# A two-layer feature-crossing kernel: the first mini's h spread by TensorE, tile 1's layer 1 put between the minis' layers 2, and w1 loaded in one piece

**Profile.** How to read it: one execution, slowest core, us unless ns; L and a number is a source line. 1 busy time by engine, 2 the same in 40 slices (tenths; PEclk the granted TensorE clock), 3 DMA queues, 4 the chain that set the end, 5 groups by cost and what they waited for, 6 DMA issues and landing times.

```text
span 1381.6 us, 19101 instructions
## 1 busy us (share of the span) xinstructions
PE 1357.2 (98%) x6476; PEld 498.2 (36%) x6476; DVE 1187.2 (86%) x410; ACT 585.1 (42%) x1478; POOL 1191.4 (86%) x433
## 2 busy tenths in 40 slices
PE   5979999999999999999999999999999999999999
PEld 3623333333333333333333333333333333333333
DVE  5869888888888889888888888888888888888885
ACT  3434344444344344444343444444443434444422
POOL 5969889898888988898988888988989888989884
PEclk9999999999999999999999999999999999999999
DMA  7736645656545556455565455564555564555630
GB/s 230 268 84 176 183 143 141 169 141 175 163 140 158 153 145 190 144 141 163 142 169 174 131 158 159 152 174 152 140 157 151 159 181 136 146 166 145 175 69 1
DMA packets 49864, 212.14 MB, mean 154 GB/s; under 512 B 6326, under 2 KB 7606, under 8 KB 45622
## 3 DMA queue, kind: packets, MB, share of 16 engines
q1 hardware_dynamic: 44274, 203.51, 51.2%
q10 hardware_dynamic: 5572, 8.40, 2.3%
HBM read 203.49 MB, written 8.39 MB: 153 GB/s over the span
## 4 chain that ended last, share of the span: by engine, by line
PE 96%; DMA 2%; DVE 1%; ACT 1%; issue 0%; SPq 0%; ACTq 0%; DVEq 0%
PE acc_b L677 60%; PE acc_a L677 32%; PE acc_a L683 3%; DMA hrep<-h_scratch 1%; DMA hrep<-h_first_scratch 1%; DVE z L500 0%; DMA hrep<-w1t 0%; ACT h L398 0%; DVE z L517 0%; DMA h_scratch<-h 0%; DMA h_first_scratch<-h 0%; ACT operand L333 0%; DVE z L508 0%; ACT operand L346 0%; SPq L242 0%
## 5 line engine op out<-in xcount | busy, mean ns | idle before, releaser
L500 DVE TENSOR_TENSOR z<-hrep,operand 128x3072 f32<-128x3072 f32 x248 | 763.1, 3087 | 121.5 <-PE acc_b L677 59.8
L677 PE MATMUL acc_b<-z,w2s 128*64 128x512 f32 x3840 | 832.4, 594 | 5.5 <-DVE z L500 5.5
L597 POOL TENSOR_TENSOR z<-hrep,xs 128x1024 f32<-128x1024 f32 x248 | 720.2, 2928 | 96.4 <-PE acc_b L677 82.2
L333 ACT COPY operand<-xs 128x1024 f32<-128x1024 f32 x368 | 371.3, 1015 | 556.4 <-DVE z L500 307.1
L677 PEld LDWEIGHTS acc_b<-z,w2s 128*64 128x64 f32 x3840 | 295.7, 137 | 536.9 <-issue 514.1
L677 PE MATMUL acc_a<-z,w1s 128*64 128x512 f32 x1920 | 417.8, 592 | 1.6 <-DVE z L500 1.6
L500 DVE TENSOR_TENSOR z<-xs,operand 128x3072 f32<-128x3072 f32 x120 | 370.4, 3088 | 44.4 <-ACT operand L333 36.5
L597 POOL TENSOR_TENSOR z<-xs 128x1024 f32<-128x1024 f32 x120 | 349.2, 2933 | 60.3 <-PE acc_b L677 60.3
L677 PEld LDWEIGHTS acc_a<-z,w1s 128*64 128x64 f32 x1920 | 147.0, 137 | 267.0 <-issue 261.2
L364 ACT ACTIVATE h<-h 128x64 f32<-128x64 f32 x256 | 61.7, 242 | 38.5 <-issue 38.5
L398 ACT ACTIVATE h<-acc_b,bias_s 128x64 f32<-128x64 f32 x240 | 71.7, 324 | 13.5 <-PE acc_b L677 12.8
(11 more groups left out here) (45 smaller groups left out, 151.2 us busy)
## 6 DMA issues: line engine op xcount, KB each, us to landing
xs<-xp SPq DMA_DIRECT2D x248, 512.0 KB, 3.3
hrep<-h_scratch SPq DMA_DIRECT2D x31, 2048.0 KB, 13.2
h_scratch<-h ACTq DMA_DIRECT2D x62, 128.0 KB, 2.7
xs<-xp SPq DMA_DIRECT2D x16, 256.0 KB, 5.6
hrep<-h_first_scratch SPq DMA_DIRECT2D x2, 1024.0 KB, 7.9
w2s<-w SPq DMA_DIRECT2D x1, 768.0 KB, 9.6
w1s<-w SPq DMA_DIRECT2D x3, 128.0 KB, 4.3
hrep<-w1t SPq DMA_DIRECT2D x3, 128.0 KB, 5.2
```

What stands on the lines that cost most here:

```text
L333: act.copy(operand[at(s, i)[1]][:, :], xs[:, x_parity, slot, :]).then_inc(operand_ready, 1)
L500: dve.tensor_tensor(z[:, place, 0:many, :], vectors(s, i, parity, 0, many), operand[buffer][:, :].unsqueeze(1).broadcast_to((P, many, W)), ...
L597: pool.tensor_tensor(z[:, place, lo:BLK, :], vectors(s, i, parity, lo, BLK), xs[:, x_parity, slot, :].unsqueeze(1).broadcast_to((P, BLK - ...
L677: mm = pe.matmul(acc[h * FEAT:(h + 1) * FEAT, :], weights, values[:, h * T:(h + 1) * T], start=first, stop=last)
```

**Old kernel.**

- median of 3 runs: 1381.04 us (1380.92 to 1381.54)
- the profiled execution: 1383.36 us, its span 1381.6 us
- busy: TensorE / VectorE / GpSimd / ScalarE: 1357.2 / 1187.2 / 1191.4 / 585.1 us
- share of TensorE in the chain that ended last: 96%
- TensorE's busy time from 200 to 1300 us: 1100.0 of 1100 us

**Computes.**

```python
for W, b in ((W1, b1), (W2, b2)):            # x: (512, 64, 64) = batch, features, embedding
    z = (x0 * h[:, None, :, :]).reshape(b_, f0 * f0, d)       # all products of x and h
    h = relu(einsum('oc,bcd->bod', W, z) + b[None, :, None])  # 4096 products -> 64 features
    xs.append(h)
pooled = sum(concatenate(xs, axis=1), axis=2)                 # over the embedding
return pooled @ Wfc.T + bfc
```

**Modification.**

- The first mini's h no longer goes through DRAM. TensorE multiplies it by a 0/1 matrix (sel, a new 256 KB input) into two of the operand tiles, and ScalarE and VectorE copy it from there to hrep. The 8 matmuls stand before the last unit of mini 1's layer 1.
- The order becomes: layer 2 of mini 0, layer 1 of tile 1, layer 2 of mini 1, layer 1 of tile 2, layer 2 of tile 1. Mini 1's h, tile 1's h and the loads of tiles 1 and 2 move with it, and the two accumulators swap roles from tile 1 on.
- w1 and its transposed twin come as one array, in one load for each of the four parts. ScalarE's queue issues the first of them and two slots of x; SyncE's queue issued them before.
- ScalarE fills one more operand of mini 1 before the ReLU of mini 0 and no longer issues that mini's stores.

```diff
-LAYER2 = MINIS * ONE
-TILE1 = LAYER2 + MINIS * TWO
-PROLOGUE = TILE1 + ONE
+FIRST2 = MINIS * ONE
+TILE1 = FIRST2 + TWO
+SECOND2 = TILE1 + ONE
+PROLOGUE = SECOND2 + TWO
...
+LAST_SLOTS = (4, 0, 1, 2, 3, 5, 6, 7)
...
-        w1t_s = hrep[:, 1].rearrange("p c t -> p (c t)")[:, 0:(C1 + 1) * FEAT].rearrange(
-            "p (c o) -> p c o", o=FEAT)
+        w1_both = hrep[:, 1].rearrange("p c t -> p (c t)")[:, 0:(C1 + 1) * 2 * FEAT].rearrange(
+            "p (c k o) -> p c k o", k=2, o=FEAT)
...
+            return n % RING, operand_of(n)
+        def operand_of(n):
+            return (n if n < FIRST2 else n + 2) % OPERANDS
...
+        def spread(h):
+            return operand[(2, 0)[h]][:, :].rearrange("p (b t) -> p b t", t=Q)
...
                 lo, hi = W1_PARTS[part]
-                sp.dma_start(w1s[:, lo:hi, :], w1[:, lo:hi, :]).then_inc(w1_loaded[part], DMA)
-                sp.dma_start(w1t_s[:, lo:hi, :], w1t[:, lo:hi, :]).then_inc(w1_loaded[part], DMA)
+                sp.dma_start(w1_both[:, lo:hi], w1[:, lo:hi]).then_inc(w1_loaded[part], DMA)
...
-            def load_h_mini(m, stored, loaded):
-                sp.wait_ge(stored, STORE_DMAS * DMA)
-                sp.dma_start(h_mini(m).rearrange("p b t -> p (b t)"),
-                             first_dram[m].unsqueeze(1).broadcast_to((NBLK, SHARE, BLK * M))
-                             ).then_inc(loaded, DMA)
...
             load_mini(0, BLK)
-            load_mini(0, 0)
-            load_w1(0)
             load_mini(0, 1)
-            load_mini(0, BLK + 1)
...
             for slot in range(BLK + 1, SLOTS):
                 load_mini(1, slot)
+            sp.dma_start(sel_s[:, :, :], sel).then_inc(sel_loaded, DMA)
             sp.dma_start(w2s[:, 0:W2_FIRST, :], w2[:, 0:W2_FIRST, :]).then_inc(w2_loaded, DMA)
-            load_h_mini(0, h_first_stored, h_first)
             sp.dma_start(w2s[:, W2_FIRST:, :], w2[:, W2_FIRST:, :]).then_inc(w2_rest_loaded, DMA)
-            load_h_mini(1, h1_stored, h_loaded[0])
             load_slot(1, 1, BLK)
             for slot in range(BLK):
                 load_slot(1, 1, slot)
             for slot in range(BLK + 1, SLOTS):
                 load_slot(1, 1, slot)
-            for slot in range(SLOTS):
-                sp.wait_ge(zv_ready, LAYER2 + TWO + slot + 1)
-                sp.wait_ge(zg_ready, LAYER2 + TWO + slot + 1)
+            sp.wait_ge(h1_stored, STORE_DMAS * DMA)
+            sp.dma_start(h_mini(1).rearrange("p b t -> p (b t)"),
+                         mini_dram.unsqueeze(1).broadcast_to((NBLK, SHARE, BLK * M))
+                         ).then_inc(h_loaded[0], DMA)
+            for i, slot in enumerate(LAST_SLOTS):
+                sp.wait_ge(zv_ready, SECOND2 + i + 1)
+                sp.wait_ge(zg_ready, SECOND2 + i + 1)
                 load_slot(2, 0, slot)
-            load_h(1, 1, 2 * (STORE_DMAS * DMA), None)
+                if slot == BLK - 1:
+                    load_h(1, 1, 2 * (STORE_DMAS * DMA), None)
...
             def free_operand(n):
-                if not (fixed(n) and n < OPERANDS):
+                if fixed(n) and FIRST2 < n < FIRST2 + OPERANDS:
+                    act.wait_ge(h_copied_v, HALVES)
+                    act.wait_ge(h_copied_a, HALVES)
+                elif fixed(n) and n == FIRST2:
+                    act.wait_ge(zv_ready, n)
+                elif not (fixed(n) and n < OPERANDS):
                     act.wait_ge(zv_ready, n - (OPERANDS - 1))
...
-            def relu_mini(m, acc, stored):
+            def relu_mini(m, acc):
                 one = slice(m * Q, (m + 1) * Q)
                 act.wait_ge(zd_used, m + 1)
                 act.activation(h1[:, one], acc[:, one], ACT.Relu, bias=bias_s[:, 0:1]
                                ).then_inc(h1_ready, 1)
-                act.wait_ge(h1_ready, m + 1)
-                for h in range(HALVES):
-                    act.dma_start(first_rows[m, :, h * Q:(h + 1) * Q],
-                                  h1[h * FEAT:(h + 1) * FEAT, one]).then_inc(stored, DMA)
...
+            lo, hi = W1_PARTS[0]
+            act.dma_start(w1_both[:, lo:hi], w1[:, lo:hi]).then_inc(w1_loaded[0], DMA)
+            for slot in (0, BLK + 1):
+                act.dma_start(xs[:, 0, slot, cols(0)], xp[0, slot, :, cols(0)]
+                              ).then_inc(x_first[0][slot], DMA)
...
             squares_mini(0)
             fill_mini(ONE, 1, BLK)
+            fill_mini(ONE + 1, 1, BLK + 1)
             act.wait_ge(weights_loaded, W_DMAS * DMA)
-            relu_mini(0, acc_a, h_first_stored)
-            for b in range(1, BLK):
-                fill_mini(ONE + b, 1, BLK + b)
+            relu_mini(0, acc_a)
+            fill_mini(ONE + 2, 1, BLK + 2)
             squares_mini(1)
-            for slot in range(TWO):
-                fill_mini(LAYER2 + slot, 0, slot)
+            fill_mini(ONE + 3, 1, BLK + 3)
+            fill_mini(FIRST2, 0, 0)
+            act.wait_ge(h_spread, 2)
+            for h in range(HALVES):
+                act.copy(h_mini(0)[:, 2:BLK, h * Q:(h + 1) * Q], spread(h)[:, 2:BLK, :]
+                         ).then_inc(h_copied_a, 1)
+            for slot in range(1, TWO):
+                fill_mini(FIRST2 + slot, 0, slot)
                 if slot == 2:
-                    relu_mini(1, acc_b, h1_stored)
+                    relu_mini(1, acc_b)
+                    act.wait_ge(h1_ready, MINIS)
+                    for h in range(HALVES):
+                        act.dma_start(mini_rows[:, h * Q:(h + 1) * Q],
+                                      h1[h * FEAT:(h + 1) * FEAT, Q:T]).then_inc(h1_stored, DMA)
                 if slot == 4:
                     pool_rows(0, 0, h1, h1_pooled)
-            act.wait_ge(h_first, DMA)
-            for slot in range(TWO):
-                fill_mini(LAYER2 + TWO + slot, 1, slot)
             fill_tile1(0)
             fill_tile1(1)
-            layer2_end(0, acc_a, TILE1)
+            squares(1, 1, BLK * DMA)
             fill_tile1(2)
-            squares(1, 1, BLK * DMA)
             fill_tile1(3)
+            for i, slot in enumerate(LAST_SLOTS):
+                fill_mini(SECOND2 + i, 1, slot)
+                if i == 2:
+                    layer1_relu(1, 1, acc_b, None)
+                if i == 4:
+                    pool_rows(0, 1, h1, h1_pooled)
...
-                    if i == ONE + 1 and not second:
-                        layer2_end(s - 1, acc_b, number(s, first_unit(s)))
+                    if i == ONE + 1:
+                        layer2_end(s - 1, acc_a, number(s, first_unit(s)))
                     if i == ONE + BLK and not last:
-                        layer1_relu(s + 1, 1 - parity, acc_a, (half + parity) * DMA)
+                        layer1_relu(s + 1, 1 - parity, acc_b, (half + parity) * DMA)
                         pool_rows(0, s + 1, h1, h1_pooled)
...
             for b in range(BLK):
                 make_mini(ONE + b, xs[:, 0, :, cols(1)])
-            dve.wait_ge(h_first, DMA)
+            dve.wait_ge(h_spread, 1)
+            for h in range(HALVES):
+                dve.tensor_copy(h_mini(0)[:, 0:2, h * Q:(h + 1) * Q], spread(h)[:, 0:2, :]
+                                ).then_inc(h_copied_v, 1)
+            dve.wait_ge(h_copied_v, HALVES)
+            dve.wait_ge(h_copied_a, HALVES)
             for slot in range(TWO):
-                make_mini(LAYER2 + slot, h_mini(0))
-            dve.wait_ge(h_loaded[0], DMA)
-            for slot in range(TWO):
-                make_mini(LAYER2 + TWO + slot, h_mini(1))
+                make_mini(FIRST2 + slot, h_mini(0))
             dve.wait_ge(xa_loaded[1], BLK * DMA)
             for b in range(BLK):
                 make_tile1(b)
+            dve.wait_ge(h_loaded[0], DMA)
+            for i in range(TWO):
+                make_mini(SECOND2 + i, h_mini(1))
...
                 make_mini(ONE + b, 1, xs[:, 0, :, cols(1)], BLK + b)
             neighbours(0, cols(1))
-            pool.wait_ge(h_first, DMA)
+            pool.wait_ge(h_copied_a, HALVES)
             for slot in range(TWO):
-                make_mini(LAYER2 + slot, 0, h_mini(0), slot)
-            pool.wait_ge(h_loaded[0], DMA)
-            for slot in range(TWO):
-                make_mini(LAYER2 + TWO + slot, 1, h_mini(1), slot)
+                make_mini(FIRST2 + slot, 0, h_mini(0), slot)
             pool.wait_ge(xa_loaded[1], BLK * DMA)
             for b in range(BLK):
                 make_tile1(b)
             pool.wait_ge(zd_used, MINIS)
             neighbours(1, slice(0, W))
+            pool.wait_ge(h_loaded[0], DMA)
+            for i, slot in enumerate(LAST_SLOTS):
+                make_mini(SECOND2 + i, 1, h_mini(1), slot)
...
-            for b in range(BLK):
+            for b in range(BLK - 1):
                 use_mini(ONE + b, 1, acc_b, part1(b), b == 0, False)
+            pe.wait_ge(h1_ready, 1)
+            pe.wait_ge(sel_loaded, DMA)
+            for row in range(BLK):
+                for h in range(HALVES):
```

(124 more changed lines are left out.)

**Outcome.** Run time stayed within half a per cent, down by 0.28%.

The kernel after takes 1377.70 us, the median of 8 runs (1376.57 to 1379.42), beside 1381.07 us for the kernel before in the same comparison: a ratio of 0.9972, 95% interval 0.9963 to 0.9982. It is faster by 3.4 us, where 15 were forecast. The profiled execution took 1378.44 us, its span is 1376.6 us.

The account below looks back on a forecast made before the run. TensorE never idles from 200 us on, so prologue savings reach the end in full. Idle 11.8 plus clock 5.5 plus start 1.0, less 1.7 and 1.5, is 15.1 us: 1366 us, range 1361 to 1373.

Parts of the forecast that it names:

- The failed step: Prologue, tile 1's h: stored with some 28 us of TensorE to come back, its 12.7 us load should land in time.
- the 5.5 us of idle time ahead of tile 1's layer 2: TensorE's wait in the prologue where tile 1's h goes through DRAM; 5.5 us, claimed to go.
- the 2.8 us of slow clock behind it: Tile 1's layer 2, 90 to 110 us: 56 wide instructions would take 11.7 us instead of 14.5, gaining 2.8 us.
- The wait of 2.1 us for the operands of mini 1: TensorE's prologue wait where mini 1's operands come late; filling the operand ahead of the ReLU would shrink it.
- that of 4.2 us for mini 0's h: TensorE's prologue wait of 4.2 us where mini 0's h goes through DRAM; taking it off DRAM would shrink it.
- 1.5 us were left for the two: Remainder of the 2.1 and 4.2 us prologue waits, the copies and the first product: about 1.5 us by estimate.
- The slow clock from 30 to 40 us: After the 4.2 us wait, 48 records would take 5.0 us instead of 7.7 at the full rate, gaining 2.7 us.
- The rival that was named: Mini 0's layer 2 at half clock, 13 us more, time 1379 to 1381 us; chances 0.03 within 0.2%, 0.02 slower.
- The spread: TensorE's added copying of mini 0's h in the prologue: 16 more instructions, costing 1.7 us at the full rate.
- The term of the start: Kernel start: w1's transposed part, issued first on the other queue, should come earlier than 7.1 us, worth about 1 us.
- three late releases after the start: TensorE's prologue waits: 2.1 us for mini 1's operands, 4.2 us for mini 0's h, 5.5 us for tile 1's h.
- the 15.1 of the sum: Total gain forecast in the prologue: 11.8 us idle, 5.5 clock and 1.0 start, less 1.7 and 1.5, is 15.1 us.

**Why the prediction was wrong.**

The main cause: in the new order tile 1's h, 2 MB that landed 12 us before VectorE read it, is loaded ahead of three loads of x (slots 5 to 7 of tile 2, 512 KB each) that are needed at once; the kernel before loaded it behind them. TensorE stands still for 8.1 us until the first of them is there and then works off its next units at half the clock. With the load of h moved behind these three, and nothing else changed, the kernel took 1367.4 us, 14.8 us less than the kernel before beside it; as changed it takes 1377.7 us, 3.4 us less.

The failed step. The prediction said that tile 1's h would land in time beside tile 2's loads, and that the 5.5 us of idle time ahead of tile 1's layer 2 and the 2.8 us of slow clock behind it would therefore go. The first half was right: h was issued at 64.1 us, landed at 78.1 and was not waited for. What the prediction put at nothing, without a reason, is what h does to the loads issued after it. Slot 5 of tile 2, issued 0.75 us behind h, took 15.45 us to land, and TensorE waited 8.1 us. The 52 wide instructions that followed took 14.10 us; at the rate of the next stage (128 in 27.47 us) they would take 11.2. So 8.3 us were booked as gone, and 8.1 plus 2.9 us came back. Nearly all of the loss is seen in layer 1 of tile 2: 25.8 us in the changed kernel, 14.8 with h loaded last. Loaded last, h made VectorE idle for 2.5 us but TensorE not at all: there is room for it behind the three loads, though not much.

A wait for an early load could have been an effect of the total amount: the DMA engines were 0.96 busy from 70 to 80 us. It was not. With h last the same data were loaded in the same stretch and TensorE had no wait between 60 and 110 us. Nor is it SyncE's queue alone: with the three slots on ScalarE's queue slot 5 still landed at 80.1 us and the time was 1377.3 us. With that and h in four loads with packets of 4 KB instead of 16 KB it landed at 73.7 us and the time fell to 1371.8. Beside the large packets h sent four times the bytes of x, 0.52 against 0.13 MB in 3 us; beside the small ones the two sent 0.40 and 0.41 MB.

The terms that held. The wait of 2.1 us for the operands of mini 1 went, and that of 4.2 us for mini 0's h shrank to 0.8 us, where 1.5 us were left for the two. The slow clock from 30 to 40 us went: the stretch now holds 96 instructions at the full clock. It had been put at 2.7 us, and the slow clock of tile 1's layer 2 at 2.8. Over whole stages the two cost 2.3 and 3.2 us, the same 5.5 in sum: before, the minis' layers 2 took 30.36 us for 256 instructions, where the first mini's 128 now take 14.03, and tile 1's layer 2 took 30.66, where it now takes 27.47. The rival that was named, mini 0's layer 2 at half the clock, did not come. The spread (TensorE's copying of mini 0's h by a 0/1 matrix) was booked at 1.7 us, and its row reads 2.00:

```profile
23.87 2.00 PE L797 MATMUL operand<-h,sel_s 64*128 64x256 f32 x16
```

The term of the start missed. The earlier first part of w1 was booked at 1.0 us. Three rows of TensorE after the change (start, us, [idle before, what ended it]) show where that went:

```profile
7.13 1.98 PE L713 MATMUL acc_a<-z,w1s 128*64 128x256 f32 x8 [7.13 <-DVE z L560]
9.76 3.31 PE L713 MATMUL acc_a<-z,w1s 128*64 128x256 f32 x24 [0.65 <-DVE w1s L554]
...
18.46 5.48 PE L713 MATMUL acc_b<-z,w1s 128*64 128x256 f32 x48 [0.78 <-DVE z L533]
```

The first product starts at 7.13 us instead of 8.28, but TensorE then waits for the second part of w1 and for mini 1's products, and mini 1 begins at 18.46 us. Before the change it began at 18.31:

```profile
18.31 1.92 PE L683 MATMUL acc_b<-z,w1s 128*64 128x256 f32 x16
22.30 5.40 PE L683 MATMUL acc_b<-z,w1s 128*64 128x256 f32 x48 [2.07 <-DVE z L508]
```

So nothing was gained. What came later sets this stage: ScalarE waited for the last part of w1 until 13.80 us (13.50 before), and VectorE's product for mini 1's first unit ended at 18.40 us (18.23 before). No run took these two apart.

One term was left out. The prediction counted three late releases after the start. The trace before has two more, in layer 1 of tile 2:

```profile
PE acc_a L677 <- DVE z L500: 1.6, 2, 1.2
```

With h loaded last these 1.6 us are gone too. That this order gains 14.8 us, near the 15.1 of the sum, is therefore partly luck: the start gave none of its 1.0 us, and the 1.6 us had not been counted.

The account closes on TensorE. Tile 1's layer 2 ended at 130.29 us before (99.63 plus 30.66), ends at 125.37 after, and at 113.82 with h last. The differences, 4.9 and 16.5 us, are those of the spans (1381.6, 1376.6 and 1365.1 us), so all that was won or lost lies ahead of it. The medians differ by 3.4 and 14.8 us, each from the kernel before in its own comparison; the profiled execution of the kernel before, 1383.36 us, was slower than its median.

**What to carry to other kernels.**

When a change moves a large load to an earlier place, do not ask only whether that load arrives in time; ask which smaller loads are issued behind it and when their users need them. Issue loads in the order of need: the position of one 2 MB load was worth 11.4 us here (14.8 less 3.4), about three quarters of what the whole change had to give. And a second queue need not get a small load past a large one: here it did not while the large one's packets were four times as long.

**What the runs showed of the hardware.**

Two DMA queues with work outstanding shared the engines by the packet rather than by the byte. With 16 KB packets on one and 4 KB on the other, each sent 32 packets from 70 to 73 us, 0.52 against 0.13 MB; with 4 KB on both, 102 and 100 packets from 73 to 76 us, 0.40 and 0.41 MB, though 135 and 86 in the 3 us before. The Trainium skill, page "DMA: Bandwidth & Descriptors", section "Queues, rings and completion order", says that each DMA engine goes round its queues and changes over at packet boundaries. The traces agree with that where the counts above go one for one; the 135 to 86 are not explained by it.

The granted clock fell again after a long wait: in the changed kernel TensorE stood still from 75.7 to 83.8 us, and from 83.8 to 88 us it had 0.50 of the full clock, 1.2 of 2.4 GHz; from 90 us on it was 1.00 again. The short waits of 0.8 us at 18 and 29 us were not followed by a fall; the clock was 1.00 from 10 to 40 us.
